# Layer-1 cross attention loads its keys and values by half sequences, semaphores are cleared inside other blocks, router weights are loaded first

## The edit

**Half-sequence loads.** `load_half` loads 750 keys and 6 tiles of values with two DMAs, and the two buffers of a sequence become four halves with a semaphore each. Halves 0 to 3, which are sequences 0 and 1, are issued by SP during `layer1_attention`; for that the buffers `c1_kv` exist from the MLP on. In the cross attention half n is issued when the products of half n-4 are done, and behind each of the halves 4 to 12 stands one of the nine pieces of the experts' weights. PE waits at every sixth tile, for that half.

**Semaphores.** The two clearing blocks are gone. POOL clears 36 semaphores of layer 0's self attention inside layer 0's cross attention, ahead of its first rounding (line 792), and 107 of layer 0's cross attention and MLP at the end of its part of `layer1_attention`. Those of layer 1 are not cleared any more.

**Router first.** The MLP loads the router's weights first, and each of its four loads has a semaphore that PE waits for just before it uses it.

```diff
-    def renew_sems(self):
-        with self.nc.Block() as block:
-            @block.gpsimd
-            def _(pool):
-                for sem in self.held:
-                    pool.sem_clear(sem)
-        ...
+    def clear_sems(self, pool):
+        for sem in self.used:
+            pool.sem_clear(sem)
...
@@ layer0_cross_attention, POOL
                 for group in range(KT // 16):
                     sum_values(group)
+                k.clear_sems(pool)
                 for n in range(PAIRS * KT):
                     pool.wait_ge(s["exp"], n + 1)
...
@@ layer0_mlp
-                for i, n in enumerate(("f0_w1", "f0_w3", "f0_w2")):
-                    sp.dma_start(w[:, i], d[n].rearrange("(c p) n -> p c n", p=128)).then_inc(s["w"], 16)
-                sp.dma_start(wr[:], d["f0_wr"].rearrange("(c p) n -> p c n", p=128)).then_inc(s["w"], 16)
+                sp.dma_start(wr[:], d["f0_wr"].rearrange("(c p) n -> p c n", p=128)).then_inc(s["wr"], 16)
+                for i, n in enumerate(("w1", "w3", "w2")):
+                    sp.dma_start(w[:, i], d["f0_" + n].rearrange("(c p) n -> p c n", p=128)).then_inc(s[n], 16)
...
-                pe.wait_ge(s["w"], 64)
+                pe.wait_ge(s["wr"], 16)
...
@@ layer1_attention
+            @block.sync
+            def _(sp):
+                for n in range(4):
+                    load_half(sp, k, n)
...
+                k.clear_sems(pool)
...
@@ layer1_cross_attention
-                load(0, 0)
-                load(1, 1)
-                load_experts(sp, k, d, s["experts"])
-                for b in range(2, B):
-                    load(b, b % 2)
+                def load(n):
+                    sp.wait_ge(s["pv"], (n - 3) * HALF_TILES)
+                    load_half(sp, k, n)
+                for n in range(4, 2 * B):
+                    load(n)
+                    if n - 4 < EXPERT_LOADS:
+                        load_expert(sp, k, d, s["experts"], n - 4)
...
-                    if i == 0:
-                        pe.wait_ge(loaded[parity], 32 + (b - parity) * 16)
-                        if isinstance(b, int) and b == 0:
-                            pe.wait_ge(s["q_heads"], C2)
+                    if i % HALF_TILES == 0:
+                        pe.wait_ge(k.half_loaded[2 * parity + i // HALF_TILES], 32 * (b // 2 + 1))
+                    if n == 0:
+                        pe.wait_ge(s["q_heads"], C2)
...
+def load_half(sp, k, n):
+    k_T, v = k.c1_kv
+    parity, half = n // 2 % 2, n % 2
+    keys, tiles = slice(half * HALF, (half + 1) * HALF), slice(half * HALF_TILES, (half + 1) * HALF_TILES)
+    sp.dma_start(k_T[:, parity, :, keys], k.k1_T.rearrange("(c p) n -> p c n", p=128)[:, :, n * HALF:(n + 1) * HALF])\
+        .then_inc(k.half_loaded[n % 4], 16)
+    sp.dma_start(v[:, parity, tiles].rearrange("p t h e -> p t (h e)"), k.v1.rearrange("(t p) n -> p t n", p=KP)[
+        :, n * HALF_TILES:(n + 1) * HALF_TILES, :]).then_inc(k.half_loaded[n % 4], 16)
```

More of the change, by code:

```diff
@@ L57, in __init__ @@
         self.nc, self.ctx = nc, ctx
-        self.held = []
+        self.held, self.used = [], []
     def sem(self, name):
@@ L62, in sem, with release_sems, retire_sems @@
         return self.held[-1]
-    def renew_sems(self):
-        with self.nc.Block() as block:
-            @block.gpsimd
-            def _(pool):
-                for sem in self.held:
-                    pool.sem_clear(sem)
-        for sem in self.held:
+    def clear_sems(self, pool):
+        for sem in self.used:
+            pool.sem_clear(sem)
+    def release_sems(self):
+        for sem in self.used:
             self.nc.release_semaphore(sem)
-        self.held = []
+        self.used = []
+    def retire_sems(self):
+        self.used, self.held = self.held, []
     def sems(self, prefix, names):
@@ L1399, in layer0_mlp @@
         ps = ctx.enter_context(nc.psum_tensor("f0_ps", [128, 8, 512], F32))
-        s = k.sems("f0", "w layer1 logits shifted exp gates h1 h1_sb h2 h2_sb mixed mixed_sb y link zero iota " + NORM_SEMS)
+        s = k.sems("f0", "wr w1 w3 w2 layer1 logits shifted exp gates h1 h1_sb h2 h2_sb mixed mixed_sb y link zero iota " + NORM_SEMS)
         logits = ps[0:TP, 0, 0:TT * E].rearrange("p (t e) -> p t e", e=E)
@@ L1427, in _ @@
                 last.then_inc(s["logits"], 1)
+                pe.wait_ge(s["w1"], 16)
                 for o in range(C2):
@@ L1433, in _ @@
                 pe.wait_ge(s["h1_sb"], 1)
+                pe.wait_ge(s["w3"], 16)
                 for t in range(TT):
@@ L1446, in _ @@
                 pe.wait_ge(s["mixed_sb"], 1)
+                pe.wait_ge(s["w2"], 16)
                 for c in range(C2):
@@ L1640, in layer1_cross_attention @@
         q_heads = sb("c1_qheads", [128, C2, 8, TOKENS])
-        k_T = sb("c1_kT", [128, 2, C2, S])
-        v = sb("c1_v", [KP, 2, TILES, H, HD + 1])
+        k_T, v = k.c1_kv
         clipped = sb("c1_clipped", [KP, 2, H * T])
@@ L1651, in layer1_cross_attention @@
         ps = ctx.enter_context(nc.psum_tensor("c1_ps", [128, 8, 512], F32))
-        s = k.sems("c1", "experts l0 l1 q q_sb q_heads zero attend scored "
+        s = k.sems("c1", "experts q q_sb q_heads zero attend scored "
                    "clip exp pv link acc_sb turned rows merged ctx_out y rs var2 std2 " + NORM_SEMS)
-        loaded = [s["l0"], s["l1"]]
         y = ps[0:TP, 0:2, :].rearrange("p b (t n) -> p (b t) n", n=D)
@@ L1908, in attention_weights @@
                     sb(cross, "c1_rs", [TP, 1]), sb(cross, "c1_maski", [KP, KT], I32))
+    k.c1_kv = (sb(cross, "c1_kT", [128, 2, C2, S]), sb(cross, "c1_v", [KP, 2, S // KP, H, HD + 1]))
     k.a1_weights = (sb(own, "a1_w", [128, 3, C2, D]), sb(own, "a1_wo", [128, C2, D]),
@@ L1930, in load_attention @@
     return 7 + 5 + len(rows_of)
+HALF = S // 2
+HALF_TILES = HALF // KP
+def load_half(sp, k, n):
+    k_T, v = k.c1_kv
+    parity, half = n // 2 % 2, n % 2
[4 more added lines that the diff above has]
+        :, n * HALF_TILES:(n + 1) * HALF_TILES, :]).then_inc(k.half_loaded[n % 4], 16)
 def expert_weights(nc, ctx, k):
@@ L1937, in expert_weights, with load_expert @@
                  sb("f1_wd", [128, EC + SC, D]))
-def load_experts(sp, k, d, loaded):
+def load_expert(sp, k, d, loaded, i):
     wr, wgu, sgu, wd = k.experts
-    sp.dma_start(wr[:], d["f1_wr"].rearrange("(c p) n -> p c n", p=128)).then_inc(loaded, 16)
-    for i in range(2):
+    if i < 2:
         sp.dma_start(wgu[:, i], d["f1_Wgu"][i].rearrange("(c p) n -> p c n", p=128)).then_inc(loaded, 16)
-        sp.dma_start(sgu[:, i], d["f1_Sgu"][i].rearrange("(c p) n -> p c n", p=128)).then_inc(loaded, 16)
-    sp.dma_start(wd[:, 0:EC, :], d["f1_Wd"].rearrange("(c p) n -> p c n", p=128)).then_inc(loaded, 16)
-    for n in range(EC, EC + SC):
+    elif i < 4:
+        sp.dma_start(sgu[:, i - 2], d["f1_Sgu"][i - 2].rearrange("(c p) n -> p c n", p=128)).then_inc(loaded, 16)
+    elif i == 4:
+        sp.dma_start(wr[:], d["f1_wr"].rearrange("(c p) n -> p c n", p=128)).then_inc(loaded, 16)
+    elif i == 5:
+        sp.dma_start(wd[:, 0:EC, :], d["f1_Wd"].rearrange("(c p) n -> p c n", p=128)).then_inc(loaded, 16)
+    else:
+        n = EC + i - 6
         at = (n - EC) * 128
@@ L2113, in program @@
         for n, sublayer in enumerate(sublayers[:phases]):
+            if n in (1, 3):
+                k.retire_sems()
+            if n in (2, 4):
+                k.release_sems()
+            if n == 3:
+                k.half_loaded = [k.sem(f"c1_half{i}") for i in range(4)]
             if n == 1:
@@ L2124, in program @@
                 expert_weights(nc, ctx, k)
-            if n in (2, 5):
-                k.renew_sems()
             sublayer(nc, k, d)
```

## The computation

```python
x = _layernorm(x + _L0_attn_ref(x, ...), axis=-1)
x = _layernorm(x + _L0_xattn_ref(x, ctx_2048, ...), axis=-1)
x = _layernorm(x + _L0_ffn_ref(x, ...), axis=-1)          # top-2 gates over 8 routes
x = _layernorm(x + _L1_attn_ref(x, ...), axis=-1)         # causal self attention with a position term
x = _layernorm(x + _L1_xattn_ref(x, ctx_2048, mask_BxS2_ik0, ...), axis=-1)
x = _layernorm(x + _L1_ffn_ref(x, ...), axis=-1)          # top-2 of 8 experts and a shared one

def _L1_xattn_ref(hidden_states, audio_tokens, attention_mask, ...):
    q, k, v = proj(hs, Wq, bq, S), proj(at, Wk, bk, T), proj(at, Wv, bv, T)    # 16 heads of 16
    scores = jnp.clip(jnp.einsum('bhsd,bhtd->bhst', q, k) / scale, -50.0, 50.0)
    scores = jnp.clip(jnp.where(attend, scores, -10000.0), -50.0, 50.0)
    probs = jax.nn.softmax(scores, axis=-1)
    ctx = jnp.einsum('bhst,bhtd->bhsd', probs, v)
    ...
```

## The kernel as it stood

| | us |
|---|---|
| median of 3 runs | 2044.66 |
| lowest and highest run | 2041.24, 2046.41 |
| the profiled execution | 2049.54 |
| its span | 2047.4 |
| PE busy in it | 1831.2 (89%) |
| VectorE, ScalarE, GpSimd busy | 1349.0, 1131.6, 968.3 |
| mean granted clock of TensorE | 0.932 of full speed |

### One profiled run, no edit

The page is one execution under the profiler, slowest core; times in us unless marked ns, Lnnn a source line. Parts: engine busy times, 40 slices in busy tenths (PEclk is TensorE's granted clock), DMA queues, the critical chain, the costliest instruction groups (busy, mean ns, idle before and its releaser), DMA issues. The chain is left out here.

```text
span 2047.4 us, 38731 instructions
## 1 busy us (share of the span) xinstructions
PE 1831.2 (89%) x15222; PEld 986.6 (48%) x15222; DVE 1349.0 (66%) x2353; ACT 1131.6 (55%) x1657; POOL 968.3 (47%) x1021
## 2 busy tenths in 40 slices
PE   7987999889999999999999999999994695888688
PEld 3476888756663333333333333333332593666444
DVE  1445777775668999999999999997102444565522
ACT  2261566555425777677777767777771453555311
POOL 1011455469505878787787878788780100000000
PEclk9998999989999999999999999999996757899789
DMA  6002544557662111110111101100101005533000
GB/s 213 0 1 53 128 121 117 129 146 174 194 188 68 21 23 24 24 24 13 24 24 23 24 13 23 24 1 6 47 27 58 3 1 144 202 132 132 1 1 9
DMA packets 103179, 132.20 MB, mean 65 GB/s; under 512 B 8879, under 2 KB 94707, under 8 KB 102644
## 3 DMA queue, kind: packets, MB, share of 16 engines
q1 hardware_dynamic: 102148, 128.39, 22.9%
q10 hardware_dynamic: 864, 1.51, 0.3%
HBM read 89.78 MB, written 38.55 MB: 63 GB/s over the span
## 5 line engine op out<-in xcount | busy, mean ns | idle before, releaser
L1124 DVE TENSOR_REDUCE c_top<-c_ps 128x1 f32<-128x500 f32 x1344 | 827.9, 671 | 85.1 <-PE c_ps L872 38.0
L792 POOL TENSOR_SCALAR c_values<-c_values 125x896 f16<-125x896 f32 x768 | 719.8, 937 | 268.6 <-ACT c_values L1340 235.2
L1340 ACT ACTIVATE c_values<-c_ps 125x896 f32<-125x896 f32 x768 | 660.7, 915 | 240.1 <-PE c_ps L949 239.8
L961 PE MATMUL c_ps<-c_values,c_total 125*32 125x448 f32 x3072 | 369.7, 552 | 1.5 <-POOL c_values L792 1.5
L872 PE MATMUL c_ps<-kx,c_qx 64*128 64x500 f16 x1152 | 315.9, 386 | 24.4 <-DVE c_top L1124 14.8
L949 PE MATMUL c_ps<-c_qx,kx 64*125 64x448 f16 x1536 | 252.9, 362 | 4.1 <-ACT c_values L1340 3.9
L872 PEld LDWEIGHTS c_ps<-kx,c_qx 64*128 64x128 f16 x1152 | 82.4, 93 | 289.6 <-DVE c_top L1124 231.6
L812 PE MATMUL c_ps<-shared_w,c_rows 128*125 128x256 f32 x768 | 184.7, 384 | 0.0
L1832 DVE TENSOR_SCALAR c_clipped<-c_ps 125x896 f32<-125x896 f32 x96 | 104.0, 1089 | 91.8 <-PE c_ps L1747 90.1
L1983 POOL MEMSET f_select<- 8x1408 f32 x1 | 1.3, 1262 | 336.2 <-POOLq L66 336.2
L812 PEld LDWEIGHTS c_ps<-shared_w,c_rows 128*125 128x125 f32 x768 | 146.4, 191 | 24.5 <-issue 0.2
(11 more groups left out here) (275 smaller groups left out, 2158.1 us busy)
## 6 DMA issues: line engine op xcount, KB each, us to landing
c_rows<-in_ctx_T SPq DMA_DIRECT2D x96, 250.0 KB, 3.4
kx<-k_parts SPq DMA_DIRECT2D x192, 93.8 KB, 3.6
v<-c_halves SPq DMA_DIRECT2D x48, 265.6 KB
c_v<-v SPq DMA_DIRECT2D x8, 1593.8 KB
k_parts<-c_parts SPq DMA_DIRECT2D x48, 250.0 KB, 2.6
k_T<-c_kback SPq DMA_DIRECT2D x48, 250.0 KB, 5.7
c_kT<-k_T SPq DMA_DIRECT2D x8, 1500.0 KB
f_wgu<-in_f_Wgu SPq DMA_DIRECT2D x2, 1408.0 KB, 10.7
```

The costliest lines, as they stand in the source:

```text
L792: nc.gpsimd.tensor_scalar(probs[:, n % SLOTS], expo[:, n % SLOTS], ROUND_AT, 1.0, ALU.add, ALU.mult).then_inc(s["rounded"], 1)
L961: nc.tensor.matmul(ps[32 * g:32 * g + 32, 3, 0:TOKENS], total[:], expo[:, n % SLOTS, g % 2, :], start=(at == 0), stop=False, skip_group_ch ...
L1124: nc.vector.tensor_reduce(top[:, pair % 2, tile, at:at + 1], ring(n)[:, 0:BLOCK], AX.X, ALU.max)\
L1340: nc.scalar.activation(expo[:, n % SLOTS], ps[0:KP, 4 + 2 * (n % 2):6 + 2 * (n % 2), 0:TOKENS], ACT.Exp, scale=UNSCALE, bias=LN255).then_i ...
```

## Timing with the edit

Faster: a run takes 2.9% less time than it did.

The changed kernel takes 1984.31 us (median of 4 runs, 1981.8 to 1992.1), the kernel before 2045.51 (4 runs beside it, 2041.24 to 2046.41): ratio 0.9711, 95% interval [0.968, 0.9742]. The profiled execution took 1981.8 us, its span 1980.1.

The account below looks back on a forecast made before the run. PE bounds layer 1's cross attention, losing time to load waits and the half clock behind them; 14.6 (clears) + 2.5 (router) + 11.9 (first load) + 40.4 (loop) = 69.4 us off 2044.66 gives 1975.3 us, range 1968 to 1991.

Parts of the forecast that it names:

- Half loads in the loop: Layer 1's cross attention: if PE never waits for half loads, the 193.9 us window shrinks to 153.5, gaining 40.4 us.
- The floor: Cross attention loop: 153.5 us from the first tile to the end of the last if PE never waits.
- I take 8.3: Loop loads: a half takes 8.3 us, 1.8 for keys and 6.5 for values; from above 11.8 us.
- its sum for half 10: Loop's DMA queue: half 10 lands at 89.5 us, wanted at 96.2; late from 9.3 us a half on.
- loads stay the bound: Rival, loop: halves arrive late, at 10.1 us a half 1984, at 11.8 us 2005; chance 0.14.
- the 2.5 us of the earlier trace rows: Loop: PE's one wait for nothing the profile shows, counted as gone; its return with half-clock tiles costs +4.2 us.
- Clears: Ahead of MLP and experts: removing both clearing blocks gains 8.9 + 5.7 = 14.6 us; clears on POOL cost nothing.
- Router: MLP start: PE waits for the router load alone, issued first, taking 3.2 us; gain 2.5 us (1.5 to 3.6).
- First load: Cross attention start: the first tile waits for q_heads alone, ready at 1709.70 instead of 1721.58; gain 11.9 us.
- The clock falls without waits: Rival, loop: half-clock rhythm is the load's own, six falls of 1.7 us, giving 1985.5; chance 0.09.
- The waits are not the load's: Rival, loop: only clears and router gain, 17.1 us, giving 2027.6; chance 0.02.
- slower: Rival, loop: half the values spread over fewer DMA engines, a half takes 18.0 us, giving 2079; chance 0.03.

Follow-up runs that it names:

- early experts: Changed kernel with the nine expert weight pieces loaded during self attention, behind the first four halves, instead of in the loop: 1976.09 us, ratio 0.9688.
- clears-only: Kernel before the change with only the semaphores' clears moved as in the change: 2026.98 us, ratio 0.9924.
- router-only: Kernel before the change with only the router's weights first and a semaphore for each MLP load: 2036.22 us, ratio 0.9977.
- whole loads: Changed kernel loading whole sequences, two during self attention, all expert pieces ahead of the loop's loads: 2005.23 us, ratio 0.9818.
- spread values: Changed kernel with each half's values loaded by two DMAs, rows 0 to 111 and 112 to 124: 1989.06 us, ratio 0.9741.
- 3.9 us with expert pieces: Changed kernel with the nine expert pieces issued behind the last half, half 15, instead of behind halves 4 to 12: 1980.49 us, ratio 0.9708.
- engines filled: Changed kernel, expert pieces in self attention, plus an unread load of a sequence's keys ahead of halves 4, 5 and 6: 1980.79 us, ratio 0.9709.

## Afterwards

### Why the prediction was right, and where it was not

The sign and the range held, and so did the mechanism of each part but one: the forecast has PE never waiting in the loop. The time was 9 us above the forecast, and 11 when the kernel was run again; the loop's miss is 10.8 us (167.8 against 157.0), and two other errors cancel.

**Half loads in the loop: 40.4 forecast, 29.7 measured in the two traces.** The floor was right: 153.5 us, and the kernel with early experts shows it. The step that failed is "I take 8.3" for a half. Alone it takes 9.5 us (keys 2.3, values 7.2 by the windows above, against 1.8 and 6.5), queued some 10.0, which is above the 9.3 from which the prediction has half 10 late. With 10.0 its sum for half 10 gives 13.4 + 3.1 + 70 + 14.9 = 101.4 us; it landed 104.4 us after the first score (1794.02 - 1689.65), wanted at 96.2. The error stands in the trace of before: 19.75 us were split into 3.6 for the keys at 423 GB/s, 13.0 for the values at 126 and 3.1 of "issue and landing". Windows of before over that same load:

```profile
1778.00:1779.00 1.00, 1.00 (x40) 0.73 (x38) 0.70 (x1) 0.45 (x1) 0.00 (x0) 1.00 0.96 160
1779.00:1780.00 1.00, 1.00 (x36) 0.72 (x36) 0.92 (x3) 0.58 (x1) 0.00 (x0) 1.00 0.85 312
...
1795.00:1796.00 1.00, 0.00 (x0) 0.00 (x0) 0.00 (x0) 0.32 (x1) 0.00 (x0) 1.00 0.32 116
1796.00:1797.00 1.00, 0.16 (x2) 0.16 (x4) 0.00 (x0) 0.00 (x0) 0.00 (x0) 1.00 0.04 13
```

Data moves from 1778 to about 1796, some 18 us, with a slow start of 160 and 312 GB/s. Halved, that is 9 us: near the decision point of 9.3 already, without any loss by size. Two rates read from the middle of a transfer left out its edges. The rival "loads stay the bound" had 10.1 us a half, and 1984 for it; that is what came. Its mechanism held too, in the form that the expert pieces spend the lead: with them out of the way nothing is late. That its time came out to the microsecond is in part luck (see "What the time hides").

The loop's 10.7 us of shortfall are 5.9 of load waits, 2.6 of idle time without a releaser (as the 2.5 us of the earlier trace rows, which the forecast counted as gone and its range let come back) and the rest half clock behind the 3.93 us wait.

**What the time hides.** The prediction says of the profiled execution that nothing in its sum depends on it. But the 40.4 us are counted from that execution's loop, which is 5 us longer than the same loop in the clears-only and router-only kernels (197.5 against 192.6 and 192.35). From such a loop the floor is some 35.9 us away, and the sum with the parts as measured some 65 us; 64.15 us is what early experts, which reach the floor, gain by the medians. On the other side, the 2044.66 us from which the sum is taken stand some 4 us above the medians of the 26 later runs of before (2040.2 to 2041.2). The two errors cancel, so that 1975.3 us is met by early experts (1976.09) partly by luck. Why the loop took longer in the trace of before, no run here shows.

**The Trainium skill's rule.** By "DMA: Bandwidth & Descriptors", section "Measured", whose table is of DMAs issued from GpSimd (these come from SP), the prediction estimated 10.4 us a half and 1988; the runs have 10.0 and 1984, nearer to that than to the sum. The fifth itself does not come out: against half of a whole load, 9 us, a half is some 5 to 10% dearer, and the estimate came near because the rates that it lowered were too high. Following its rule of at least 1 MiB a DMA would have cost time here: whole loads, above 1 MiB, give 2005.

**Clears: 14.6 forecast, 14.3 in the traces (9.0 + 5.3), 13.9 with the clears alone.** The 143 clears take 44 ns each, under the bound of 75, and show up in nobody's wait:

```profile
L67 POOLq EVENT_SEMAPHORE_RANGE_CLEAR  x143: 44/44/48, 548.9 to 1605.2; - x143
```

**Router: 2.5 forecast, 3.15 in the MLP's length, 4.6 alone.** The product starts 1.7 us into its stage, and not 3.2: the load of 8 KB, first on an empty queue, lands in 1.7 us, below the lower bound of 2.1. The mechanism was right, the size was too careful.

**First load: 11.9 forecast, 11.4 measured**, and the query path ends last, as said. "The clock falls without waits" fell: with early experts PE runs the loop at 1.00 from 1721.6 to 1844.7 us without a break. "The waits are not the load's" and "slower" fell with the waits.

### What to carry to other kernels

Read a transfer's time from its first to its last busy window, not from the rate in its middle, when the margin is thinner than its edges. Lead in a queue belongs to whatever is issued into it: put bulk loads that are wanted later into a stage whose DMA engines are idle, ahead of the tight loop or behind it, not between its loads. And a faster load is not free when nobody waits for it: a bunched transfer that fills all DMA engines can stop a compute engine, where a slower one on a few engines runs beside it unnoticed. Before a forecast is counted from one trace, compare the same stage in a second one: here an untouched loop differed by 5 us, and an untouched self attention by 3.4.

### What the hardware showed that was not expected

PE stands with no releaser while all DMA engines are full: 5.9 us with three loads into a spare buffer, 10.7 us with spread values, 3.9 us with expert pieces, none at all with early experts and values on few engines (share 0.39 while they move). That loads which fill the engines are enough, whatever they carry, is shown. That full engines always stop PE is not so: the first spare load (4 us at 1.01) and the 2.3 us of a half's keys with early experts (0.96) did not. By what way is argued: the instruction queue's own 16384-byte packets, which in the stretch from 1700 to 1775 us begin at most 6.0 us apart with early experts, begin 8.7 and 8.9 us apart around the two long idle times with engines filled, though each takes 0.9 to 1.4 us in both. The spacing alone does not tell cause from effect: in the changed kernel such packets begin 10.0 us apart around the 3.93 us wait for a load. The Trainium skill's "Runtime: NRT & Kernel Launch", section "Instruction fetch mechanics", has each engine's instructions come in 16 KiB blocks over a DMA queue of its own, a cost "mostly hidden"; the size and a queue apart agree with the trace, and that the cost came out of hiding while the engines were full is what the argument supposes. Which engine's instructions were in a late packet, no run here shows.
